# Four blocks through two buffers for the weights of a gated expert layer, in place of a shared weight page

## The chip, the cores and the metric

The kernel runs on one core of one Trainium2 chip. The metric is the device time of an execution in microseconds; of the kernel before there are three runs. One more execution was profiled, and all rows below come from it. Engines are called by what they do: TensorE (PE in the rows, PEld for its weight loads), VectorE (DVE), ScalarE (ACT), GpSimd (POOL) and SyncE (SP), which here issues nearly all DMAs and runs the barrier between stages.

## The reference

The reference is a chain of blocks on 2048 tokens of 128 features. Each is an attention, a state-space mixer or a feed-forward layer, added to the running x. The layer that matters here, `L1_ffn`, appears twice, on both sides of `L1_attn`:

```
x = x + 0.5 * _L1_ffn_ref(_layernorm(x), router_w, gate_w, gate_b, up_w, up_b, down_w, down_b)
x = x + _L1_attn_ref(_layernorm(x), ...)
x = x + 0.5 * _L1_ffn_ref(_layernorm(x), ...)
```

It has 8 experts with 256 hidden features each. Every expert computes `(silu(x @ gate + gate_b) * (x @ up + up_b)) @ down + down_b`; a softmax router keeps the two largest of 8 probabilities, and the outputs are summed with them. The kernel computes all 8 experts for all tokens. Another layer, `L3_ffn`, also appears twice, at the two ends of the last block: a small attention and then 8 experts of 512 hidden features with a relu, all weighted by a softmax.

## The kernel before, in words

After some setup the kernel runs `L0Ffn`, `L0Attn` and `L0Ffn` over all tokens, with DRAM between them. The second `L0Ffn` ends in two passes over batches of 8 experts (class `Experts`), whose weights SP loads into two buffers of 768 KB, expert by expert (line 1782); GpSimd gathers rows ahead of them and adds results into DRAM behind them (line 1801).

Then comes the loop of line 3070: four groups of 512 tokens, and for each group 14 stages in a row: L1Ffn, L1Attn, L1Ffn, L2Ffn, L2Project, L2Delta, L2Mix, L2Ffn (`to_l3`), L3Ffn, L3Mamba, L3Mlp, L3Attention, L3Mlp, L3Ffn (`in_l3`). At its end `Stream.swap` (line 158) puts x aside for its way to DRAM and takes the next group's x. The order of the work is written out by hand: each engine has its own instruction stream, and within a stage they wait for each other by semaphores. Every stage ends in `Kit.end` (line 108): each engine drains and reports to SP; SP waits for the four others, clears the stage's semaphores and lets all go. So a stage begins on all engines at once and ends with the slowest of them, SP included.

Stage tiles lie in one region of SBUF, the arena, which each stage lays out anew through `Arena`. Weights lie in one of two places: "resident", loaded once (line 3045), and "page", a region of 8192 columns of 128 partitions that is loaded anew. `load_page` (line 3174) issues four DMAs on SP's queue; `page_loaded` (line 3183) makes SP wait for them. The page first holds what the first layers need. Ahead of the last passes over the L0 experts it is loaded with the weights of L1Ffn (`to_l1`, line 3056), at the fourth stage of each group with the `L3f_tiles` of L3Ffn (line 3073; waited for at line 3076, four stages on), and in the last stage of each group with L1Ffn's again:

```
                    if name == "sp" and n == page_to_l1:
                        used = -(-dram["weights_L1f"].shape[1] // (2 * P))
                        eng.wait_ge(kit.sem("down_done"), used)
                        load_page(kit, eng, dram["weights_L1f"])
                        page_loaded(kit, eng)
```

Here SP waits until as many of L3Ffn's 32 units are done as have had their weights in the columns that are overwritten (6304 columns, 25 units).

`L1Ffn` and `L3Ffn` share `Norm`, `Router` and `Mlp`. `Norm` (line 264) runs on VectorE and GpSimd while TensorE does 24 matmuls of no use but to stay warm (line 311); then TensorE turns the result (line 314) and ScalarE copies it to `nT` (line 320). The router's matmuls follow (line 451). `Mlp.tensor` (line 347) goes over units of 128 hidden features, 16 in L1Ffn: `up(u)` is one matmul with the gate's weights (line 353) and one with the up weights (line 355), `down(u)` four matmuls back to token rows (line 366). TensorE runs `up(u + 1)` ahead of `down(u)`. ScalarE applies the function with the gate's bias (line 395), VectorE adds the up bias and multiplies (line 410), and after every second unit VectorE adds the expert's output to x (line 532). Each matmul shows as two or more rows in the trace, since it is in float32.

Of the kernel before, what the change touches and what calls it, by code (L numbers as in the profile page):

```python
# [29 lines left out]
P = 128  # L30
D = 128
# [11 lines left out]
class Own:  # L43


    def __init__(self, eng, sem):
        self.eng, self.sem, self.n = eng, sem, 0
# [276 lines left out]
class Mlp:  # L324
# [5 lines left out]


    def __init__(self, kit, mem, src, units, per, kind, func, first, down, second=None, bias1=None, bias2=None,
                 use=None, extra=None, tag=""):
        self.k, self.src, self.U, self.per, self.kind, self.func = kit, src, units, per, kind, func
        self.first, self.second, self.down = first, second, down
        self.bias1, self.bias2, self.use, self.extra, self.tag = bias1, bias2, use, extra, tag
        self.a = [mem(GT) for _ in range(2)]
        self.h = [mem(GT) for _ in range(2)]
        self.E = units // per
# [7 lines left out]
    def tensor(self, pe, aside={}):  # L347
        k, nc = self.k, self.k.nc

        def up(u):  # L350
            if u >= 2:
                pe.wait_ge(self.s("h_ready"), u - 1)
            ins = nc.tensor.matmul(k.bank[u % 2][:, :], self.first(u), self.src[:, :], start=True, stop=True)  # L353
            if self.kind == "gated":
                ins = nc.tensor.matmul(k.bank[2 + u % 2][:, :], self.second(u), self.src[:, :], start=True, stop=True)  # L355
            ins.then_inc(self.s("up_ready"), 1)

        def down(u):
# [13 lines left out]
            ins.then_inc(self.s("down_done"), 1)  # L372

        up(0)
        for u in range(self.U):
            if u + 1 < self.U:
                up(u + 1)
            down(u)
            if u in aside:
                aside[u](pe)  # L380
# [156 lines left out]
class L1Ffn:  # L537


    def __init__(self, kit):  # L540
        self.k = kit
        mem = Arena(kit)
        self.norm = Norm(kit, mem, kit.x, 1e-5)
        self.router = Router(kit, mem, kit.nT, "L1f_", True, 0.5)
        self.mlp = Mlp(kit, mem, kit.nT, 16, 2, "gated", ACT.Silu,
                       first=lambda u: kit.row("L1f_gate", u * P, (u + 1) * P),
                       second=lambda u: kit.row("L1f_up", u * P, (u + 1) * P),
                       down=lambda u: kit.row("L1f_down", u * D, (u + 1) * D),
                       bias1=lambda u: kit.row("L1f_gate_b", u, u + 1),
                       bias2=lambda u: kit.row("L1f_up_b", u, u + 1), use=self.router.use)  # L550

    def tensor(self, pe):
        self.norm.tensor(pe, self.k.bank[7])
# [15 lines left out]
        self.norm.gpsimd(pool)  # L569

    def sync(self, sp):
        pass

# [2432 lines left out]
def build(nc, dram, out, columns, width):  # L3006
    with ExitStack() as ctx:
        kit = Kit(nc, ctx, columns, width)
        const = Constants(kit)
        binarised, of_l1, of_l2, of_l3 = Binarise(kit), PrepL1(kit), PrepL2(kit), PrepL3(kit)  # L3010
# [3 lines left out]
        l0_ffn, l0_attn = L0Ffn(kit, dram), L0Attn(kit)  # L3014
        chain = [(l0_ffn, dram["x"], y[0]), (l0_attn, y[0], y[1]), (l0_ffn, y[1], y[2])]

        l1_ffn, l1_attn, l2_ffn, l3_ffn = L1Ffn(kit), L1Attn(kit, of_l1), L2Ffn(kit, binarised), L3Ffn(kit)
        s2, s3 = L2State(kit, of_l2), L3State(kit, of_l3)
        to_l3 = [l1_ffn, l1_attn, l1_ffn, l2_ffn, L2Project(kit, s2), L2Delta(kit, s2), L2Mix(kit, s2), l2_ffn]
        in_l3 = [l3_ffn, L3Mamba(kit, s3), L3Mlp(kit, s3, "m", False), L3Attention(kit, s3),  # L3020
                 L3Mlp(kit, s3, "a", True), l3_ffn]
        stages = to_l3 + in_l3
        page_to_l3 = 3
        page_to_l1 = len(stages) - 1
        block = ctx.enter_context(nc.Block())

        def whole(eng, name, method):

            kit.stage = 0
            kit.own = {name: Own(eng, kit.own_sems[name])} if name in kit.own_sems else {}  # L3030
            if name == "sp":
                page_loaded(kit, eng)
            else:
                eng.wait_ge(kit.base_in, 16)
            kit.end(eng, name)
            method(const)(eng)
            kit.end(eng, name)

            def load_rest():

                n = width["resident"]
                step = (n - BASE + WEIGHT_DMAS - 1) // WEIGHT_DMAS
                for i in range(WEIGHT_DMAS if name == "sp" else 0):
                    a, b = BASE + i * step, min(n, BASE + (i + 1) * step)
                    eng.dma_start(kit.W["resident"][:, a:b], dram["weights_resident"][:, a:b])\
                        .then_inc(kit.weights_in, 16)

            def prepare():

                if name != "sp":  # L3050
                    eng.wait_ge(kit.weights_in, 16 * WEIGHT_DMAS)
                for stage in (binarised, of_l1, of_l2, of_l3):
                    method(stage)(eng)
                    kit.end(eng, name)

            def to_l1():

                if name == "sp":
                    load_page(kit, eng, dram["weights_L1f"])

            for n, (stage, a, b) in enumerate(chain):
                stage.run(eng, name, method, a, b, n_ext, load_rest if n == 0 else None,
                          to_l1 if n == len(chain) - 1 else None)
                if n == 0:
                    prepare()
            stream = Stream(kit, y[2], out)
            if name == "sp":
                page_loaded(kit, eng)
            stream.begin(eng, name)
            with eng.Fori(0, GROUPS) as g:  # L3070
                for n, stage in enumerate(stages):
                    if name == "sp" and n == page_to_l3:
                        load_page(kit, eng, dram["weights_L3f"])
                    method(stage)(eng)
                    if name == "sp" and n == len(to_l3) - 1:
                        page_loaded(kit, eng)
                    if name == "sp" and n == page_to_l1:

                        used = -(-dram["weights_L1f"].shape[1] // (2 * P))
                        eng.wait_ge(kit.sem("down_done"), used)  # L3080
                        load_page(kit, eng, dram["weights_L1f"])
                        page_loaded(kit, eng)
                    kit.end(eng, name)
                stream.swap(eng, name, g)
            stream.finish(eng, name)
# [32 lines left out]
def pack(i):  # L3118

    def tiles(a, cols):  # L3120
        n = a.shape[0] // P
        return a.reshape(n, P, cols).transpose(1, 0, 2).reshape(P, n * cols)

    def spread(a):
# [5 lines left out]
        "ones": np.ones((P, P), np.float32),  # L3130
        "minus_half": np.full((P, 8), -0.5, np.float32),
        "iota8": spread(np.arange(8, dtype=np.float32)),
        "L1f_gate": i["L1_ffn_gate_w"].transpose(1, 0, 2).reshape(P, -1),
        "L1f_up": i["L1_ffn_up_w"].transpose(1, 0, 2).reshape(P, -1),
        "L1f_down": tiles(i["L1_ffn_down_w"].reshape(-1, D), D),
        "L1f_gate_b": i["L1_ffn_gate_b"].reshape(-1, P).T,
        "L1f_up_b": i["L1_ffn_up_b"].reshape(-1, P).T,
        "L1f_down_b": i["L1_ffn_down_b"],
# [9 lines left out]
    for page, prefixes in PAGES.items():  # L3148
        mine = [n for n in w if n.startswith(prefixes)] if prefixes else \
            [n for n in w if not any(p and n.startswith(p) for p in PAGES.values())]  # L3150
        at, parts = 0, []
        for name in mine:
            a = w[name]
            columns[name] = ("page" if prefixes else "resident", at, a.shape[0], a.shape[1])
            if a.shape[0] < P:
# [9 lines left out]
PAGES = {  # L3165
    "first": ("L0f_", "L0a_", "L2f_w", "L3a_diff", "L3a_reach", "L2a_fir_long_pe", "below_", "token_parts", "iota256",
              "mask_neg", "head_rows"),
    "L1f": ("L1f_gate", "L1f_up", "L1f_down"),
    "L3f": ("L3f_tiles",),
    "resident": (),  # L3170
}
# [30 lines left out]
```

## Time and profile before

| | us |
|---|---|
| three runs, median (lowest to highest) | 4060.29 (4054.2 to 4066.76) |
| the profiled execution | 4073.22 |
| its span, first to last instruction | 4071.4 |
| TensorE matmuls, busy | 2918.7 (72%) |
| TensorE weight loads, busy (beside matmuls) | 2000.1 (49%) |
| VectorE, busy | 1896.3 (47%) |
| ScalarE, busy | 1186.2 (29%) |
| GpSimd, busy | 480.4 (12%) |

The mean granted TensorE clock was 0.818 of its full speed. The shares are averages over stages with different limits, so they say little about one stage. The chain of waits is of more use: it goes back from the last instruction, at each step to what released it. "Issue" in it is time in which the engine waited for nothing that the profile shows. A name with a q (SPq, DVEq) is an engine's own queue: semaphore, branch, drain and DMA-issuing instructions.

### The profile page before, as it was taken

The page shows a single profiled execution, that of the slowest core. Times are in us where ns is not written, and L with a number is a line of the kernel's source. Part 1 is how long each engine was busy: PE and PEld are TensorE (multiplying, and loading weights), DVE is VectorE, ACT ScalarE, POOL GpSimd, SP SyncE. Part 2 cuts the span into 40 slices and gives each one's busy share as a digit, 9 for nine tenths or more (in the row PEclk, how much of TensorE's full clock was granted, in tenths as well). Part 3 has the DMA queues.
Part 4 walks back from the last instruction along what each step waited for, and adds up shares of the span by engine and source line. Part 5 has one row for each costly group of instructions (what it writes and reads, how often), then busy time and mean ns, then how long its engine had stood idle before and what let it go on. Part 6 is the DMA issues. An engine that isn't in the chain of part 4 may idle for free.

```text
span 4071.4 us, 55034 instructions
## 1 busy us (share of the span) xinstructions
PE 2918.7 (72%) x21448; PEld 2000.1 (49%) x21504; DVE 1896.3 (47%) x5237; ACT 1186.2 (29%) x2070; POOL 480.4 (12%) x484
## 2 busy tenths in 40 slices
PE   4254676526759877686887868868787796887768
PEld 3144454325525655463464545525564562565545
DVE  3833554582374434426553352475425427442442
ACT  2012454201243122423322333242132434322242
POOL 0043211005230100001210000031000003010000
PEclk8577888757879689888886988978698897977988
DMA  3032000105201000010100000101000010100001
GB/s 117 16 95 73 11 5 10 38 0 149 56 0 42 2 1 1 1 38 1 42 2 0 1 1 1 38 0 43 1 1 1 1 38 1 42 2 1 1 1 38
DMA packets 48601, 92.65 MB, mean 23 GB/s; under 512 B 4160, under 2 KB 36928, under 8 KB 46272
## 3 DMA queue, kind: packets, MB, share of 16 engines
q1 hardware_dynamic: 37104, 80.54, 5.6%
q0 software_dynamic: 11264, 8.92, 1.5%
q8 instruction: 156, 2.56, 0.3%
q14 instruction: 77, 0.63, 0.1%
HBM read 78.70 MB, written 12.32 MB: 22 GB/s over the span
## 4 chain that ended last, share of the span: by engine, by line
PE 57%; DVE 21%; ACT 8%; DMA 5%; issue 4%; POOL 2%; SPq 1%; DVEq 1%; POOLq 1%; ACTq 0%; another core or an unknown queue 0%
PE bank L366 10%; PE bank L353 10%; PE bank L311 3%; DMA between<-x_out 3%; DVE arena L1738 2%; PE bank L355 2%; DVE arena L983 2%; DMA between<-arena 1%; PE bank L2063 1%; PE bank L1830 1%; ACT arena L1317 1%; PE bank L1831 1%; PE bank L1840 1%; DVE arena L1684 1%; PE bank L2793 1%
## 5 line engine op out<-in xcount | busy, mean ns | idle before, releaser
L366 PEld LDWEIGHTS bank<-weights_page,arena 128*128 128x128 f32 x3200 | 421.2, 193 | 202.5 <-issue 169.2
L366 PE MATMUL bank<-weights_page,arena 128*128 128x128 f32 x3200 | 427.6, 278 | 9.8 <-DVE arena L410 5.4
L353 PE MATMUL bank<-nT,weights_page 128*128 128x512 f32 x800 | 428.3, 620 | 0.0
L311 PE MATMUL bank<-ident_bf 128*128 128x256 bf16 x1440 | 247.3, 351 | 192.6 <-SPq L115 170.7
L302 POOL TENSOR_TENSOR arena<-arena,weights_sb 128x4 f32<-128x4 f32 x64 | 64.6, 1009 | 2411.6 <-DVE arena L288 1859.7
L532 DVE SCALAR_TENSOR_TENSOR x_res<-bank,arena,x_res 128x128 f32<-128x128 f32 x512 | 143.7, 343 | 349.5 <-PE bank L366 349.5
L311 PEld LDWEIGHTS bank<-ident_bf 128*128 128x128 bf16 x1440 | 175.9, 125 | 257.1 <-issue 203.7
L390 ACT ACTIVATE arena<-bank,weights_sb 128x512 f32<-128x512 f32 x288 | 197.7, 687 | 287.9 <-PE bank L353 287.2
L892 PE MATMUL bank<-arena,weights_sb 128*128 128x512 f32 x128 | 109.4, 950 | 135.8 <-DVE arena L993 135.8
L320 ACT COPY nT<-bank 128x512 f32<-128x512 f32 x60 | 35.1, 585 | 560.6 <-PE bank L314 560.6
L410 DVE SCALAR_TENSOR_TENSOR arena<-bank,weights_page,arena 128x512 f32<-128x512 f32 x128 | 96.1, 750 | 172.8 <-ACT arena L395 156.9
L395 ACT ACTIVATE arena<-bank,weights_page 128x512 f32<-128x512 f32 x128 | 87.8, 686 | 215.1 <-PE bank L355 215.1
L355 PE MATMUL bank<-nT,weights_page 128*128 128x512 f32 x288 | 148.3, 597 | 0.0
L353 PEld LDWEIGHTS bank<-nT,weights_page 128*128 128x128 f32 x800 | 128.6, 199 | 18.4 <-issue 16.5
L1336 ACT ACTIVATE arena<-bank 128x512 f32<-128x512 f32 x192 | 108.5, 596 | 66.5 <-PE bank L1196 62.6
L892 PEld LDWEIGHTS bank<-arena,weights_sb 128*128 128x128 f32 x128 | 27.8, 270 | 202.2 <-DVE arena L993 202.2
L1415 DVE TENSOR_REDUCE arena<-bank 128x2 f32<-128x512 f32 x128 | 82.8, 686 | 84.6 <-PE bank L1156 84.6
L1893 DVE TENSOR_TENSOR arena<-arena,bank 128x256 f32<-128x256 f32 x128 | 53.9, 421 | 142.3 <-PE bank L1840 56.5
L1862 ACT COPY arena<-bank 128x256 f32<-128x256 f32 x32 | 11.9, 372 | 357.0 <-PE bank L1818 357.0
L1661 PE MATMUL bank<-arena,weights_sb 128*128 128x48 f32 x64 | 21.2, 431 | 131.2 <-DVE arena L1684 127.1
L1801 POOL DMA_INDIRECT between<-arena x64 | 99.7, 1558 | 102.2 <-DMA between<-arena 59.4
L983 DVE TENSOR_TENSOR_SCAN arena<-arena 128x514 f32<-128x514 f32 x64 | 108.7, 1699 | 0.3
(525 smaller groups left out, 5897.9 us busy)
## 6 DMA issues: line engine op xcount, KB each, us to landing
arena<-L_experts SPq DMA_DIRECT2D x32, 768.0 KB, 4.5
weights_page<-weights_L3f SPq DMA_DIRECT2D x16, 1024.0 KB, 8.6
weights_page<-weights_L1f SPq DMA_DIRECT2D x20, 788.0 KB, 6.9
x_next<-between SPq DMA_DIRECT2D x18, 256.0 KB, 2.9
weights_sb<-weights_resident SPq DMA_DIRECT2D x7, 609.5 KB, 8.0
between<-x_out SPq DMA_DIRECT2D x12, 256.0 KB, 2.4
weights_page<-weights_first SPq DMA_DIRECT2D x4, 678.0 KB, 9.8
n_and_scores<-arena SPq DMA_DIRECT2D x8, 288.0 KB, 2.4
```

What stands on the lines that cost most here:

```text
L311: nc.tensor.matmul(bank[:, 0:2 * P], k.identb[:, 0:P], k.identb[:, 0:2 * P], start=True, stop=True)
L353: ins = nc.tensor.matmul(k.bank[u % 2][:, :], self.first(u), self.src[:, :], start=True, stop=True)
L355: ins = nc.tensor.matmul(k.bank[2 + u % 2][:, :], self.second(u), self.src[:, :], start=True, stop=True)
L366: ins = nc.tensor.matmul(out, self.h[u % 2][:, t * P:(t + 1) * P], self.down(u), start=(i == 0 and t == 0), stop=last and not self.extra, ...
L390: nc.scalar.activation(self.h[u % 2], k.bank[u % 2][:, :], self.func, **kw)\
L395: nc.scalar.activation(self.a[u % 2], k.bank[u % 2][:, :], self.func, **kw)\
L410: ins = nc.vector.scalar_tensor_tensor(self.h[u % 2], k.bank[2 + u % 2][:, :], self.bias2(u), self.a[u % 2], ALU.add, ALU.mult)
L532: ins = nc.vector.scalar_tensor_tensor(k.x[:, t, :], y[:, t * D:(t + 1) * D], self.probs[:, t, e:e + 1], k.x[:, t, :], ALU.mult, ALU.add)
L892: nc.tensor.matmul(b[4][:, :], k.w("ident"), self.hc[(n - 1) % 2], start=(n == 1), stop=(n == self.N), skip_group_check=True).then_inc(k.s ...
L983: nc.vector.tensor_tensor_scan(self.h[n % 2].rearrange("p b s -> p (b s)"), self.a[n % 3].rearrange("p b s -> p (b s)"), self.v[n % 3].rea ...
L1336: nc.scalar.activation(self.pT[n % 2][:, i * 4 * P:(i + 1) * 4 * P], b[3 + i][:, :], ACT.Exp)\
L1801: nc.gpsimd.indirect_dma_start(dst, bass.IndirectOffsetOnAxis(ap=self.idx[:, c:c + 1], axis=0), self.out[:, j, h, :], None, compute_op=ALU ...
```

## The change

L1Ffn no longer reads its weights from the page. They are laid out in DRAM unit by unit (gate, up and down tile of 128 columns each: a `UNIT` of 384 columns), and SP loads them during the stage in four blocks of four units (1536 columns, 768 KB, one DMA each) into two buffers in the arena. The first two are issued as soon as the stage begins; the third waits until four units' down-projections are done, the fourth until eight are. TensorE waits for a block ahead of its first unit. The two biases, which lay in the page, become resident, as does the bias of the down-projection: 160 columns. The page is loaded once with `L3f_tiles`, at the place where L1Ffn's weights were loaded before the loop, and never again; the loads and waits inside the loop go.

```
 class L1Ffn:
+    UNIT, BLOCK = 3 * P, 4
+    def __init__(self, kit, weights):
+        self.k, self.weights = kit, weights
         mem = Arena(kit)
+        self.block = [mem(self.BLOCK * self.UNIT) for _ in range(2)]
+
+        def part(u, i):
+            at = u % self.BLOCK * self.UNIT + i * P
+            return self.block[u // self.BLOCK % 2][:, at:at + P]
...
-                       first=lambda u: kit.row("L1f_gate", u * P, (u + 1) * P),
-                       second=lambda u: kit.row("L1f_up", u * P, (u + 1) * P),
-                       down=lambda u: kit.row("L1f_down", u * D, (u + 1) * D),
+                       first=lambda u: part(u, 0), second=lambda u: part(u, 1), down=lambda u: part(u, 2),
...
+    def arrives(self, pe, u):
+        if u % self.BLOCK == 0:
+            c = u // self.BLOCK
+            pe.wait_ge(self.k.sem(f"block_in{c % 2}"), 16 * (c // 2 + 1))
...
     def sync(self, sp):
-        pass
+        n = self.BLOCK * self.UNIT
+        for c in range(16 // self.BLOCK):
+            if c >= 2:
+                sp.wait_ge(self.k.sem("down_done"), self.BLOCK * (c - 1))
+            sp.dma_start(self.block[c % 2], self.weights[:, c * n:(c + 1) * n])\
+                .then_inc(self.k.sem(f"block_in{c % 2}"), 16)
...
 class Mlp:
         def up(u):
+            if self.arrives:
+                self.arrives(pe, u)
             if u >= 2:
                 pe.wait_ge(self.s("h_ready"), u - 1)
...
-            def to_l1():
+            def to_l3():
                 if name == "sp":
-                    load_page(kit, eng, dram["weights_L1f"])
+                    load_page(kit, eng, dram["weights_L3f"])
...
             with eng.Fori(0, GROUPS) as g:
-                for n, stage in enumerate(stages):
-                    if name == "sp" and n == page_to_l3:
-                        load_page(kit, eng, dram["weights_L3f"])
+                for stage in stages:
                     method(stage)(eng)
-                    if name == "sp" and n == len(to_l3) - 1:
-                        page_loaded(kit, eng)
-                    if name == "sp" and n == page_to_l1:
-
-                        used = -(-dram["weights_L1f"].shape[1] // (2 * P))
-                        eng.wait_ge(kit.sem("down_done"), used)
-                        load_page(kit, eng, dram["weights_L1f"])
-                        page_loaded(kit, eng)
                     kit.end(eng, name)
                 stream.swap(eng, name, g)
...
-        "L1f_gate": i["L1_ffn_gate_w"].transpose(1, 0, 2).reshape(P, -1),
-        "L1f_up": i["L1_ffn_up_w"].transpose(1, 0, 2).reshape(P, -1),
-        "L1f_down": tiles(i["L1_ffn_down_w"].reshape(-1, D), D),
+        "L1f_units": np.stack([i["L1_ffn_gate_w"].transpose(1, 0, 2).reshape(P, -1, P),
+                               i["L1_ffn_up_w"].transpose(1, 0, 2).reshape(P, -1, P),
+                               tiles(i["L1_ffn_down_w"].reshape(-1, D), D).reshape(P, -1, D)], 2).reshape(P, -1),
...
-    "L1f": ("L1f_gate", "L1f_up", "L1f_down"),
+    "L1f": ("L1f_units",),
```

## Rows read from the trace of the kernel before

**Rows 1.** The page: the chain that ended last, by engine.
```profile
PE 57%; DVE 21%; ACT 8%; DMA 5%; issue 4%; POOL 2%; SPq 1%; DVEq 1%; POOLq 1%; ACTq 0%; another core or an unknown queue 0%
```

**Rows 2.** Waits of SP: who waited for what, us in total, times, longest.
```profile
SPq L3185 <- DMA weights_page<-weights_L1f: 37.4, 4, 9.4
```

**Rows 3.** SP's drains, 1824 to 1828 us: count, ns (min/median/max), first and last start.
```profile
L111 SPq DRAIN  x2: 7/7/7, 1824.4 to 1826.3; - x2
```

**Rows 4.** Chain of waits between the first two groups: start, us, what.
```profile
1824.87 0.86 DVEq L111
1825.73 0.02 SPq L114
...
1827.42 4.34 issue
1831.76 4.84 PE bank L311 x24
```

**Rows 5.** The loop's line: TensorE's branches in the run, SP's at 1827 to 1830.
```profile
L3070 PEldq COMPARE_BRANCH  x4: 79/3855/4500, 1827.7 to 4066.8; - x4
...
L3070 SPq COMPARE_BRANCH  x1: 45/45/45, 1828.9 to 1828.9; - x1
```

**Rows 6.** Fourth stage: the barrier in the chain; the page's DMAs and their landing.
```profile
1268.20 0.15 SPq L115
...
L3180 SPq DMA_DIRECT2D weights_page<-weights_L3f x4: 340/426/702, 1268.6 to 1269.9; - x4
...
DMA to landing us min/median/max: 5.4/8.5/11.5
```

**Rows 7.** Windows, third group's two L2Ffn: length, busy of each engine, clock, DMA share, GB/s.
```profile
2769.90:2786.10 16.20, 13.85 (x76) 9.37 (x76) 3.23 (x14) 4.62 (x6) 1.01 (x1) 0.96 0.65 259
...
2942.30:2958.60 16.30, 14.47 (x76) 9.94 (x76) 3.23 (x14) 4.62 (x6) 1.01 (x1) 0.91 0.00 1
```

**Rows 8.** Line 1782 at a pass's head: two expert loads and their landings.
```profile
L1782 SPq DMA_DIRECT2D arena<-L_experts x2: 333/333/333, 997.2 to 997.7; - x2
...
DMA to landing us min/median/max: 4.4/5.2/6.0
```

**Rows 9.** Chain of waits, head of the third stage (L1Ffn), first group.
```profile
1214.33 0.20 SPq L115
...
1220.25 1.07 PE bank L451 x8
```

**Rows 10.** Chain of waits in that stage: down(3), down(4) and up(8).
```profile
1235.48 0.89 PE bank L366 x8
...
1238.09 0.89 PE bank L366 x8
...
1244.20 0.86 PE bank L353 x2
```

**Rows 11.** Chain of waits, experts of the second L0Ffn: the first load, the last unit.
```profile
919.52 11.17 DMA arena<-L_experts
...
981.20 0.05 DVE arena L1893
```

**Rows 12.** Line 139 at 1828 to 1830 us: the load of x_next and its landing.
```profile
L139 SPq DMA_DIRECT2D x_next<-between x1: 404/404/404, 1828.3 to 1828.3; - x1
...
DMA to landing us min/median/max: 4.3/4.3/4.3
```

**Rows 13.** Line 362, TensorE's second wait before a down-projection, in the run.
```profile
L362 PEldq EVENT_SEMAPHORE  x96: 51/51/51, 1097.9 to 4055.6; - x96
```

**Rows 14.** Line 3180 at 917 to 920 us: the page's DMAs ahead of the experts.
```profile
L3180 SPq DMA_DIRECT2D weights_page<-weights_L1f x4: 367/429/688, 917.2 to 918.5; - x4
...
DMA to landing us min/median/max: 4.2/6.9/10.0
```

**Rows 15.** Windows: the third stage (L1Ffn) in the first two groups.
```profile
1214.30:1268.20 53.90, 50.19 (x240) 32.29 (x240) 27.02 (x89) 13.56 (x20) 1.03 (x1) 0.96 0.00 1
1966.90:2023.00 56.10, 52.23 (x240) 33.13 (x240) 27.11 (x89) 13.56 (x20) 1.02 (x1) 0.94 0.00 1
```

More of the change, by code:

```diff
@@ L332, in __init__ @@
     def __init__(self, kit, mem, src, units, per, kind, func, first, down, second=None, bias1=None, bias2=None,
-                 use=None, extra=None, tag=""):
+                 use=None, extra=None, tag="", arrives=None):
         self.k, self.src, self.U, self.per, self.kind, self.func = kit, src, units, per, kind, func
@@ L336, in __init__ @@
         self.bias1, self.bias2, self.use, self.extra, self.tag = bias1, bias2, use, extra, tag
+        self.arrives = arrives
         self.a = [mem(GT) for _ in range(2)]
@@ L537 @@
 class L1Ffn:
-    def __init__(self, kit):
-        self.k = kit
+    UNIT, BLOCK = 3 * P, 4
+    def __init__(self, kit, weights):
+        self.k, self.weights = kit, weights
         mem = Arena(kit)
+        self.block = [mem(self.BLOCK * self.UNIT) for _ in range(2)]
+        def part(u, i):
+            at = u % self.BLOCK * self.UNIT + i * P
+            return self.block[u // self.BLOCK % 2][:, at:at + P]
         self.norm = Norm(kit, mem, kit.x, 1e-5)
@@ L545, in __init__ @@
         self.mlp = Mlp(kit, mem, kit.nT, 16, 2, "gated", ACT.Silu,
-                       first=lambda u: kit.row("L1f_gate", u * P, (u + 1) * P),
-                       second=lambda u: kit.row("L1f_up", u * P, (u + 1) * P),
-                       down=lambda u: kit.row("L1f_down", u * D, (u + 1) * D),
+                       first=lambda u: part(u, 0), second=lambda u: part(u, 1), down=lambda u: part(u, 2),
                        bias1=lambda u: kit.row("L1f_gate_b", u, u + 1),
-                       bias2=lambda u: kit.row("L1f_up_b", u, u + 1), use=self.router.use)
+                       bias2=lambda u: kit.row("L1f_up_b", u, u + 1), use=self.router.use, arrives=self.arrives)
+    def arrives(self, pe, u):
+        if u % self.BLOCK == 0:
+            c = u // self.BLOCK
+            pe.wait_ge(self.k.sem(f"block_in{c % 2}"), 16 * (c // 2 + 1))
     def tensor(self, pe):
@@ L3015, in build @@
         chain = [(l0_ffn, dram["x"], y[0]), (l0_attn, y[0], y[1]), (l0_ffn, y[1], y[2])]
-        l1_ffn, l1_attn, l2_ffn, l3_ffn = L1Ffn(kit), L1Attn(kit, of_l1), L2Ffn(kit, binarised), L3Ffn(kit)
+        l1_ffn, l1_attn, l2_ffn, l3_ffn = L1Ffn(kit, dram["weights_L1f"]), L1Attn(kit, of_l1), L2Ffn(kit, binarised), L3Ffn(kit)
         s2, s3 = L2State(kit, of_l2), L3State(kit, of_l3)
-        to_l3 = [l1_ffn, l1_attn, l1_ffn, l2_ffn, L2Project(kit, s2), L2Delta(kit, s2), L2Mix(kit, s2), l2_ffn]
-        in_l3 = [l3_ffn, L3Mamba(kit, s3), L3Mlp(kit, s3, "m", False), L3Attention(kit, s3),
+        first_half = [l1_ffn, l1_attn, l1_ffn, l2_ffn, L2Project(kit, s2), L2Delta(kit, s2), L2Mix(kit, s2), l2_ffn]
+        second_half = [l3_ffn, L3Mamba(kit, s3), L3Mlp(kit, s3, "m", False), L3Attention(kit, s3),
                  L3Mlp(kit, s3, "a", True), l3_ffn]
-        stages = to_l3 + in_l3
-        page_to_l3 = 3
-        page_to_l1 = len(stages) - 1
+        stages = first_half + second_half
         block = ctx.enter_context(nc.Block())
@@ L3054, in prepare @@
                     kit.end(eng, name)
-            def to_l1():
+            def to_l3():
                 if name == "sp":
-                    load_page(kit, eng, dram["weights_L1f"])
+                    load_page(kit, eng, dram["weights_L3f"])
             for n, (stage, a, b) in enumerate(chain):
                 stage.run(eng, name, method, a, b, n_ext, load_rest if n == 0 else None,
-                          to_l1 if n == len(chain) - 1 else None)
+                          to_l3 if n == len(chain) - 1 else None)
                 if n == 0:
```

## The prediction

> **What bounds the kernel now.** I read the page's summary and chain first, then SP's waits, then the chain of waits where the weight page is reloaded, and last the stages of the gated layer. The span is 4071.4 us, inside an execution of 4073.2 us; the median of three runs is 4060.3, so I work the changes out on the profiled execution and put their sum on the median. 57% of the chain is TensorE, 21% VectorE and only 5% DMA [rows 1]: transfers matter only where one of them ends last, and the reader should look for exactly those places.
>
> The reload of the page at the end of each group looks like one. SP waits 37.4 us, four times about 9.4, for weights_L1f at line 3185 [rows 2]. But the stage does not end on SP. In the first pass its drain, which follows that wait, stands at 1824.4 [rows 3], while VectorE drains until 1825.73, and only then is the barrier complete [rows 4]. SP had 1.3 us to spare; its idle time costs nothing. After the swap come 4.34 us of "issue" before TensorE's first matmul of the next group [rows 4]. In that time TensorE sits in the loop's compare-and-branch: 3.9 us by the median, 4.5 at most, 0.08 where the loop is left [rows 5].
>
> **The change part by part.**
>
> *The reload at the group's end goes*: four loads of 788 KB, their issues on SP, and the waits of lines 3080 and 3082. What is late next is VectorE's drain, which the page does not touch. Gain 0; the bounds are 0 and the 37.4 us of the wait. I take 0, since the chain names VectorE.
>
> *The load of the tile weights in each group goes* (line 3073), with the wait at line 3076. It is issued at the head of the fourth stage, lands 11.5 us after the last of its four issues [rows 6], and is asked for four stages later, so it costs nothing now. Nor did it slow the engines beside it: the fourth stage with the load, at 259 GB/s and a granted clock of 0.96, took 16.20 us, and the same code four stages later without it 16.30 us at 0.91 [rows 7]. Gain 0; the pair puts a load's effect on its neighbours at -0.1 us a stage, with the clock mixed in.
>
> *Blocks 0 and 1 at the head of each L1Ffn stage* (8 stages). The trace has this very pattern: expert weights, two DMAs of 768 KB issued 0.5 us apart at a stage's head, landed 4.4 and 6.0 us after their issues [rows 8]. In the fourth stage SP's first issue comes 0.4 us after its clear of the barrier (1268.6 against 1268.20) [rows 6]. So in the third stage, cleared at 1214.33, block 0 lands at 1214.3 + 0.4 + 4.4 = 1219.1. The first matmul that reads it can start when the router's matmuls end, 1220.25 + 1.07 = 1221.3 [rows 9]. It is 2.2 us early, hidden by the norm and TensorE's 24 warming matmuls; with no cover it would cost the 4.8 us up to its landing. Block 1 lands near 1214.3 + 0.9 + 6.0 = 1221.2. Units repeat every 1238.09 - 1235.48 = 2.61 us, and unit 8 starts at 1244.20 [rows 10], so unit 4, the first to read block 1, starts at 1244.2 - 4 x 2.61 = 1233.8. Cost 0.
>
> *Blocks 2 and 3.* SP waits for four units' down-projections, then reloads buffer 0. The fourth, down(3), starts at 1235.48 and takes 0.89; unit 8, which reads block 2, starts at 1244.20 [rows 10]. That is 7.8 us for a landing of 4.4: 3.4 to spare. Block 3, from down(7) to unit 12, has the same. Behind SP's last wait stands only its arrival at the barrier, eight units before the end. Cost 0. The worst landing of an expert load on the chain, 11.17 us, had a page ahead of it [rows 11]; landing so late, each block would cost 3.4 us.
>
> *At the group's head* the output write and the load of x_next stand ahead of the blocks on SP's queue. SP takes the branch at 1828.9 in 45 ns [rows 5], so it issues block 0 near 1829.3. x_next, issued at 1828.3, lands 4.3 us later, at 1832.6 [rows 12]; block 0 follows by the 0.5 + 6.0 - 4.4 = 2.1 us that lay between the two expert landings, at about 1834.7. TensorE's warming ends at 1831.76 + 4.84 = 1836.6 [rows 4], and turning, router and first unit come after. Cost 0.
>
> *The added wait on TensorE* stands before units 0, 4, 8 and 12; queued behind it are the unit's two up-projections, for which ScalarE and VectorE would wait. Where two waits meet, the trace shows one as an instruction of 51 ns on TensorE's queue, 96 times at line 362 [rows 13]: at every second down-projection from down(4) on. Yet down(4), at 1238.09, takes the same 0.89 us as down(3), which has none [rows 10]. Three such waits in 8 stages give 1.2 us as the upper end, 0 as the lower; I take 0, by that pair.
>
> *Before the loop* the page loaded ahead of the last experts becomes 4.19 MB of tiles in place of 3.23 MB. Here a transfer does end last: the first expert's weights, issued behind the page, landed 11.17 us later, on the chain, and TensorE's work runs on from there to 981.20, where VectorE's last piece leads to the final two adds [rows 11]. What the page adds comes through in full. The tiles' page landed 1269.9 + 11.5 - 1268.6 = 12.8 us after its first issue [rows 6], the old one 918.5 + 10.0 - 917.2 = 11.3 [rows 14]: 1.5 us more. By bytes, 0.97 MB at 0.79 MB in 2.1 us is 2.6. I take 2.0, between them; cover elsewhere there is none.
>
> *Resident weights* grow by 160 columns, 80 KB, 0.2 us at the same rate, in a transfer under the choosing of experts. Cost 0, at most 0.2.
>
> The sum is +2.0 us, from +1.4 (the lower page term less the 0.1 of rows 7) to +4.0 (2.6 + 1.2 + 0.2): 4075 us for the profiled execution, 4062.3, or 4062, on the median.
>
> **The rivals.** *Code loading at the loop's head.* The block loads meet the time in which the engines fetch the loop's first instructions. For it: the branch's 3.9 us is on the chain in three groups, and TensorE's warming behind it too [rows 4, 5]. Against it: the output write and x_next share that time already. A landing of 4.4 us holds 2.1 of transfer, so the blocks begin to flow between 1829.3 and 1831.6, when most of the fetch is done. If both blocks' 2 x 2.1 us went ahead of what is left of it, three groups would cost 12.6 us: 4074.9, slower. It decides from 3.4 us lost in each group. If the two share by turns, at most the overlap, 1831.8 - 1829.3 = 2.5 us, is doubled: 7.5 us in three groups, 4070 at most, still no change.
> The Trainium skill (DMA: Bandwidth & Descriptors, Queues, rings and completion order) has each DMA engine take turns between the queue rows that have work, a packet at a time; by it the sharing is the one that holds. No row here shows a block load and the fetch together at the loop's head.
>
> *Late blocks.* At 11.2 us of landing, block 0 would be 0.4 + 11.2 - 7.0 = 4.6 us late and blocks 2 and 3 3.4 each: 11.4 x 8 = 91 us, 4153, slower. It needs a landing over 6.6 us for block 0, or 7.8 for the later ones; rows 8 say 4.4.
>
> *The end wait was real.* If SP did hold the barrier, up to 37 us go: 4025. Rows 3 and 4 speak against it.
>
> *The clock.* The same stage took 53.9 us at 0.96 and 56.1 at 0.94 [rows 15], and the three runs range from 4054 to 4067. The change alters nothing that stands before a fall of the clock; the sum of such draws moves a median by some microseconds, rarely by 12.
>
> **How the numbers follow.** A measurement of this kernel can tell about 0.3%, 12 us, from no change: 4048 to 4072.5. The forecast has 0.72, sharing by turns 0.07, the fetch put off in full 0.08, late blocks 0.03, the end wait 0.04, draws of the clock beyond 12 us 0.06, evenly to both sides. Slower is 0.08 + 0.03 + 0.03 = 0.14, faster 0.04 + 0.03 = 0.07, the same 0.79. The range runs from 4050, the forecast with a lucky clock, to 4076, which takes in the fetch put off in full.
>
> **What would show it.** Right: unit 8's up-projection follows down(6) without a gap; TensorE waits for no DMA in the gated layer; the group's last barrier falls when VectorE has drained; blocks land 4.4 and 6 us after their issues; the first expert load behind the page takes 12.7 to 13.8 us. Wrong: a branch over 4.5 us on TensorE at the loop's head, a first up-projection later than 8 us after the barrier in the third stage, or a last barrier of a group that falls right behind VectorE's last work and not behind its drain.

## The result, and the profile after

Over 20 runs each, the changed kernel took 4071.73 us in the median (4055.67 to 4093.95) and the kernel before 4059.6 (4037.14 to 4074.79). The ratio is 1.0033, with a 95% interval of 1.0017 to 1.0049: slower by 12 us, between 7 and 20. The profiled execution took 4069.48 us, with a span of 4067.7. That is less than the 4071.4 of the profiled execution before, so one pair of profiles does not show this difference as a total. It can only be looked for in the pieces. The same kernel before gave means of 4072.6, 4075.3 and 4069.0 us in the three later sessions, against 4058.7 in these 20 runs; so below, times are compared only within a session.

First the page of the changed kernel: the span, the engines' busy time, and the chain by engine [rows 1].

```profile
span 4067.7 us, 55050 instructions
PE 2914.9 (72%) x21448; PEld 1996.5 (49%) x21504; DVE 1896.1 (47%) x5237; ACT 1186.0 (29%) x2070; POOL 480.9 (12%) x484
...
PE 56%; DVE 22%; ACT 8%; DMA 5%; issue 4%; POOL 2%; SPq 1%; POOLq 1%; DVEq 1%; ACTq 0%; another core or an unknown queue 0%
...
arena<-L_experts SPq DMA_DIRECT2D x32, 768.0 KB, 4.5
arena<-weights_L1f SPq DMA_DIRECT2D x32, 768.0 KB, 4.4
...
weights_page<-weights_L3f SPq DMA_DIRECT2D x4, 1024.0 KB, 8.7
```

The first line of engines gives busy us, share and instructions. The last three lines count DMA issues, with KB each and median time to landing. The 20 loads of weights_L1f into the page are gone, and 32 block loads have come, landing in 4.4 us. Of the 16 loads of the tiles 4 are left.

The chain of waits in the third stage of the first group is the one to hold against [rows 9, 10] (start, us, what). Lines have moved: 454 is the router's, 369 the down-projection, 356 the first up-projection.

```profile
1206.86 0.20 SPq L115
...
1212.98 1.07 PE bank L454 x8
...
1228.21 0.89 PE bank L369 x8
...
1230.82 0.89 PE bank L369 x8
...
1236.04 0.89 PE bank L369 x8
1236.93 0.86 PE bank L356 x2
```

These are down(3), down(4), down(6) and up(8). down(6) ends at 1236.93, and up(8), the first reader of block 2, starts at 1236.93. From down(3) to down(4) are 2.61 us, as before. In the whole execution no engine is seen waiting for a block. The block loads of that stage, and the first two at the head of the second group, by their line, with time from issue to landing (shortest, median, longest):

```profile
L591 SPq DMA_DIRECT2D arena<-weights_L1f x4: 328/328/432, 1207.2 to 1239.6; - x4
...
DMA to landing us min/median/max: 4.0/4.5/6.0
...
L591 SPq DMA_DIRECT2D arena<-weights_L1f x2: 420/824/1227, 1818.1 to 1819.4; - x2
...
DMA to landing us min/median/max: 6.8/7.0/7.3
```

In the third stage the blocks land as the expert weights of [rows 8] do. At the group's head they take 6.8 to 7.3 us (up to 7.5 in the whole run), so block 0 is there by 1818.1 + 7.3 = 1825.4, and TensorE reads it only after the warming, the turning and the router, which end at 1827.9: 2.5 us to spare. One of the two issues held SP for 1227 ns. Now the chain between the first two groups, against [rows 4], and TensorE's branches at the loop's line, against [rows 5].

```profile
1813.68 0.86 DVEq L111
1814.54 0.02 SPq L114
...
1816.23 4.26 issue
```

```profile
L3088 PEldq COMPARE_BRANCH  x4: 79/3808/4289, 1816.4 to 4063.2; - x4
```

VectorE's drain ends the group as before. The branch takes 3.8 us by the median and 4.3 at most, where it took 3.9 and 4.5 without any block load beside it. But the two hardly met. The branch between these groups ends near 1816.4 + 4.0 = 1820.4, and of the 357 DMA packets between 1819 and 1820 us 354 are under 2 KB, so they are those of the output write and of x_next; a block's rows are 6 KB. At the other two heads it is the same: the bulk of the blocks flowed after the branch.

The eight L1Ffn stages were taken as windows; of that view only the line of sums is shown, first of the kernel before, then of the changed one:

```profile
sum 450.00, PE 407.40 PEld 261.23 DVE 216.29 ACT 113.59 POOL 8.14; mean PE 50.93 PEld 32.65 DVE 27.04 ACT 14.20 POOL 1.02
sum 450.00, PE 407.31 PEld 260.79 DVE 216.43 ACT 113.59 POOL 8.15; mean PE 50.91 PEld 32.60 DVE 27.05 ACT 14.20 POOL 1.02
```

They take 450.0 us in both, with TensorE busy for 407 us in both and its granted clock between 0.92 and 0.97 in both, though 32 blocks flow in one and none in the other. This is one execution of each.

One piece did grow. The chain at the head of the experts' first pass in the second L0Ffn, against [rows 11]:

```profile
912.97 14.23 DMA arena<-L_experts
...
927.34 1.19 PE bank L1850 x2
```

The first expert's weights land 14.23 us after their issue, and 11.17 before: 3.06 us more, on the chain. That layer's passes as windows (length, busy time of PE, PEld, DVE, ACT and POOL with counts, granted clock, DMA share, GB/s):

```profile
916.60:996.40 79.80, 49.48 (x272) 43.70 (x272) 18.77 (x57) 15.24 (x40) 40.28 (x32) 0.82 0.53 148
910.10:992.70 82.60, 49.59 (x272) 43.60 (x272) 18.64 (x57) 15.24 (x40) 40.29 (x32) 0.81 0.53 155
992.70:1067.20 74.50, 48.41 (x272) 42.63 (x272) 18.94 (x57) 15.24 (x40) 40.13 (x32) 0.82 0.44 114
```

The first line is the first pass before, 79.8 us; the two others are the passes of the changed kernel. So 3 us have a place, and the other 9 of the measured 12 had none yet.

### The profile page after: what moved, and what is told of

Its sections match the earlier page's. It is cut to its first block, busy times and chain, and to the rows that moved or that the text cites. A ratio compares the mean times of both kernels' runs of the same rounds, so it can differ in the third digit from the quotient of the medians.

```text
span 4067.7 us, 55050 instructions
## 1 busy us (share of the span) xinstructions
PE 2914.9 (72%) x21448; PEld 1996.5 (49%) x21504; DVE 1896.1 (47%) x5237; ACT 1186.0 (29%) x2070; POOL 480.9 (12%) x484
## 4 chain that ended last, share of the span: by engine, by line
PE 56%; DVE 22%; ACT 8%; DMA 5%; issue 4%; POOL 2%; SPq 1%; POOLq 1%; DVEq 1%; ACTq 0%; another core or an unknown queue 0%
PE bank L369 10%; PE bank L356 10%; PE bank L311 3%; DMA between<-x_out 3%; PE bank L358 3%; DVE arena L1758 2%; DVE arena L1003 2%; DMA between<-arena 2%; PE bank L2083 1%; DVE arena L1704 1%; PE bank L314 1%; PE bank L2813 1%; ACT arena L939 1%; ACT arena L1337 1%; PE bank L1248 1%
## 5 line engine op out<-in xcount | busy, mean ns | idle before, releaser
L311 PE MATMUL bank<-ident_bf 128*128 128x256 bf16 x1440 | 236.7, 341 | 190.1 <-SPq L115 168.7
L369 PEld LDWEIGHTS bank<-weights_page,arena 128*128 128x128 f32 x2176 | 287.4, 194 | 134.5 <-issue 118.3
L356 PE MATMUL bank<-nT,weights_page 128*128 128x512 f32 x544 | 293.9, 626 | 0.0
L369 PE MATMUL bank<-weights_page,arena 128*128 128x128 f32 x2176 | 289.9, 278 | 3.8 <-DVE arena L416 3.8
L393 ACT ACTIVATE arena<-bank,weights_sb 128x512 f32<-128x512 f32 x288 | 197.7, 687 | 287.7 <-PE bank L356 287.0
L413 DVE SCALAR_TENSOR_TENSOR arena<-bank,weights_sb,arena 128x512 f32<-128x512 f32 x128 | 96.1, 751 | 175.2 <-ACT arena L398 159.2
L369 PEld LDWEIGHTS bank<-arena 128*128 128x128 f32 x1024 | 132.9, 191 | 67.7 <-issue 52.0
L398 ACT ACTIVATE arena<-bank,weights_sb 128x512 f32<-128x512 f32 x128 | 87.8, 686 | 218.1 <-PE bank L358 218.0
L369 PE MATMUL bank<-arena 128*128 128x128 f32 x1024 | 136.4, 276 | 5.9 <-DVE arena L413 5.4
L356 PE MATMUL bank<-nT,arena 128*128 128x512 f32 x256 | 136.1, 614 | 0.0
L358 PE MATMUL bank<-nT,arena 128*128 128x512 f32 x256 | 133.2, 602 | 0.0
```

What stands on the lines that cost most here:

```text
L311: nc.tensor.matmul(bank[:, 0:2 * P], k.identb[:, 0:P], k.identb[:, 0:2 * P], start=True, stop=True)
L393: nc.scalar.activation(self.h[u % 2], k.bank[u % 2][:, :], self.func, **kw)\
L398: nc.scalar.activation(self.a[u % 2], k.bank[u % 2][:, :], self.func, **kw)\
L413: ins = nc.vector.scalar_tensor_tensor(self.h[u % 2], k.bank[2 + u % 2][:, :], self.bias2(u), self.a[u % 2], ALU.add, ALU.mult)
```

## The experiments

My theories were these. A: the wider page ahead of the experts is the price of the change, some 3 us, and all else is free. B: the blocks cost the missing 9 us in the gated layer, in waits or in their weight on other engines. C: the missing part is no cause at all but draws of TensorE's clock, or a delay ahead of the loop moves those draws. D: the missing page traffic or the place of the code costs it.

Since C speaks of the clock, I read every run together with its mean granted clock, of which each timed run has one. The unchanged kernel was timed in each of three sessions. Over their 176 runs of the whole kernel, time falls by 3.57 us for each 0.001 of mean clock (95%: 3.29 to 3.84). Single runs differ by about 10 us (standard deviation), but only by 4.4 about that line. "At equal clock" below means the distance between two such lines with a common slope, within one session; its 95% bound is about 3 us for 12 runs. It holds what a kernel loses at the same clock, and not what it would lose by having a lower one. That is looked for in the mean clocks themselves.

The draws can be seen in the trace of the changed kernel. These windows are the same stage, L2Delta, in the second and the third group:

```profile
2069.30:2135.60 66.30, 57.16 (x1060) 49.78 (x1060) 32.74 (x100) 9.35 (x29) 10.43 (x16) 0.80 0.01 2
2811.70:2885.00 73.30, 64.02 (x1060) 54.92 (x1060) 33.03 (x100) 9.31 (x29) 10.43 (x16) 0.71 0.01 2
```

The work is the same to the last instruction. At a granted clock of 0.80 it takes 66.3 us and at 0.71 it takes 73.3, far more than the 3 us that are looked for.

**The wider page alone (page_wide).** The kernel before, with this behind the page's load ahead of the experts, and SP's later wait widened to five DMAs:

```
+                    w = dram["weights_L1f"].shape[1]
+                    eng.dma_start(kit.W["page"][:, w:PAGE], dram["weights_L3f"][:, w:PAGE]).then_inc(kit.page_in, 16)
```

> The kernel before, with one thing of the change: ahead of the second passes of the experts the page gets 1888 columns more (a fifth DMA of 0.97 MB), so that 4.19 MB stand ahead of the first expert's weights. Theory A (the wider page is the term that was too small, and the rest of the change is free): the first expert load takes about 14 us instead of 11.2, and the kernel is 3 us slower than before. Theory B (the four blocks cost something in the gated layer): also 3 us here, and the other 9 to 10 of the change's 12 us are missing. Theory C (a delay ahead of the loop alone shifts how the granted clock falls on the stages): here already 10 us or more.

Its chain at that place and its first pass:

```profile
922.58 13.77 DMA arena<-L_experts
...
919.20:999.80 80.60, 47.94 (x272) 42.24 (x272) 18.62 (x57) 15.27 (x40) 40.29 (x32) 0.82 0.56 158
```

The load took 2.6 us more than before. The timed ratio was 1.0023 (1.0001 to 1.0046), and at equal clock the kernel was 3.5 us slower (0.6 to 6.4), which agrees with A's 3 us. The plain means differ by 6.2 us, with 6 as bound, so they cannot tell 3 from 10.

**The blocks with the old page traffic (blocks_only).** The changed kernel, with 3.2 MB ahead of the experts, and with the two loads and waits inside the loop put back:

```
+                    if name == "sp" and n == 3:
+                        load_page(kit, eng, dram["weights_L3f"])
                     method(stage)(eng)
+                    if name == "sp" and n == 7:
+                        page_loaded(kit, eng)
+                    if name == "sp" and n == len(stages) - 1:
+                        eng.wait_ge(kit.sem("down_done"), -(-WAS // (2 * P)))
+                        load_page(kit, eng, dram["weights_L3f"][:, 0:WAS])
+                        page_loaded(kit, eng)
```

> The change, with the page's traffic of before put back: 3.2 MB ahead of the experts, the tiles' load in each fourth stage, and 3.2 MB and the wait for it at the end of each group's last stage (with columns of the tiles as data, so the last layer's first groups of columns are the same bytes). What is left of the change is the streaming of the four blocks, the biases' place and TensorE's added waits. Theory A: within 2 us of before. Theory B: 9 to 10 us slower than before. Theory C (clock): no forecast of its own, but a lower mean granted clock would go with a longer time.

The ratio was 1.0016 (0.9993 to 1.0039): the plain means differ by 1.8 us, at equal clock it is 4.2 (1.3 to 7.1). The first fits A, but its bound is 6.6 us. The second lies above A's 2 us and under B's 9 to 10. It also lies where the next two kernels and page_wide lie: all four, timed together, are 3.5 to 4.2 us slower than before at equal clock, blocks_only with the old 3.2 MB ahead of the experts, page_wide and held with 4.2 MB, page_late with none there. Their distances to each other are under 1 us, with a bound of 3.6. So the whole times of these four do not show that the page is the cost; that rests on the trace of its load, and on in_loop below.

**No streaming (held).** The changed kernel with two blocks in a region of their own, loaded once; units 8 to 15 read the weights of units 0 to 7, and the block loads and TensorE's waits are left out:

```
...
-            at = u % self.BLOCK * self.UNIT + i * P
-            return self.block[u // self.BLOCK % 2][:, at:at + P]
+            at = u % (2 * self.BLOCK) * self.UNIT + i * P
+            return self.held[:, at:at + P]
```

> The change without its streaming: two blocks lie in a region of their own, loaded once beside the resident weights; units 8 to 15 of the gated layer use the weights of units 0 to 7, which leaves the work the same and the values not. No weight is loaded in the loop; the wide page stays ahead of the experts. Theory A: the time of the change as it is less 0, that is 3 us slower than before. Theory B: 9 to 10 us faster than the change, about 3 us slower than before. If the 12 us stay, they are in neither the blocks nor their waits: then in the missing page traffic or in how the code lies (theory D).

The ratio was 1.0006 (0.9980 to 1.0031); at equal clock 3.7 us slower than before (0.8 to 6.6). With no block loads and no block waits the cost is about what theory A says, and the first expert load took 14.3 us. B predicted that about 9 us would come back against the changed kernel, which at equal clock is 4.5 slower than before in two other sessions (below): by that 0.8 came back, inside the bounds.

**The page in halves behind the experts' loads (page_late).** The changed kernel, with this in each of the two passes behind the eighth expert's load, in place of the load ahead of them:

```
+                    eng.dma_start(kit.W["page"][:, bass.ds(i * (PAGE // 2), PAGE // 2)],
+                                  dram["weights_L3f"][:, bass.ds(i * (PAGE // 2), PAGE // 2)])\
+                        .then_inc(kit.page_in, 16)
```

> The change, with the tiles' page loaded in two halves of 2.1 MB, each at the end of one of the two last passes of experts, behind the eighth expert's load, instead of whole ahead of the first. All theories: the first expert load falls from 14.2 us to about 4.5, TensorE starts there some 8 us earlier (its gathered rows come at about 925 - 917 = 8 us, so 6 to 8 us are to be had). Theory A: 6 to 8 us faster than the change, 3 to 5 us faster than before. Theory B: still 2 to 5 us slower than before. If the half pages slow the adds at the end of each pass (3.3 us each now), up to 5 us a pass are lost again.

It was no gain: ratio 1.0006 (0.9983 to 1.0029), at equal clock 3.9 us slower than before (1.0 to 6.8), where A had 3 to 5 us faster. The expert load left the chain, but GpSimd's adds into DRAM came in its place. The chain of its first pass and the page's DMAs:

```profile
971.19 7.85 DMA between<-arena
...
981.64 3.27 DMA between<-arena
...
L3077 SPq DMA_DIRECT2D weights_page<-weights_L3f x2: 347/348/348, 969.5 to 1048.8; - x2
...
DMA to landing us min/median/max: 8.9/9.1/9.3
```

The half page was issued at 969.5. The add that ran beside it took 7.85 us and the one after it 3.27. The adds follow one another, so the 4.6 us stay. In the second pass too one add beside the half page was waited for 7.8 us. The first pass took 78.8 us and the second 79.4, against 82.6 and 74.5 in the changed kernel. The last sentence of the expectation had named this.

**The page in the loop, none ahead of the experts (in_loop).** The changed kernel without the load ahead of the experts, and with the tiles' load of the kernel before, which [rows 7] showed to be free. SP's wait for the page ahead of the loop goes too:

```
-                stage.run(eng, name, method, a, b, n_ext, load_rest if n == 0 else None,
-                          to_l3 if n == len(chain) - 1 else None)
+                stage.run(eng, name, method, a, b, n_ext, load_rest if n == 0 else None, None)
...
+                    if name == "sp" and n == 3:
+                        load_page(kit, eng, dram["weights_L3f"])
                     method(stage)(eng)
+                    if name == "sp" and n == 7:
+                        page_loaded(kit, eng)
```

> The change, with the tiles' page loaded as before at the head of each group's fourth stage and waited for four stages later, and nothing loaded ahead of the last passes of experts. The first expert load falls from 14.2 us to about 4.5, and the first pass of experts from 82.6 to about 76.6 us, which is what the same pass of the first L0Ffn took, where no page stood ahead. Theory A (the page ahead of the experts is the whole price of the change): 6 us faster than the change and 3 faster than before. Theory B (the blocks cost 9 us or so in the gated layer): still 3 to 6 us slower than before. Theory C (the clock's draws): the loads' difference shows in the pass of experts, and the rest goes with the mean granted clock of each run.

This one is faster than both: 4063.29 us in the median, where the kernel before had 4077.28 in the same session, with a ratio of 0.9976 (0.9960 to 0.9992). At equal clock it is 5.7 us faster than before (2.6 to 8.8) and 8.9 faster than the changed kernel of that session (5.3 to 12.4). The chain at the head of its first pass, and its two passes:

```profile
923.86 4.81 DMA arena<-n_and_scores,arena
...
929.86 1.22 PE bank L1850 x2
...
921.00:996.50 75.50, 47.93 (x272) 42.20 (x272) 18.63 (x57) 15.28 (x40) 40.31 (x32) 0.84 0.45 114
996.50:1071.60 75.10, 47.66 (x272) 41.98 (x272) 18.64 (x57) 15.27 (x40) 40.13 (x32) 0.84 0.45 113
```

The expert load has left the chain and the gather of rows ends last. TensorE's first up-projection comes 929.86 - 921.00 = 8.9 us after the pass begins, against 17.2 in the changed kernel. The first pass is 7.1 us shorter than the changed kernel's and 4.3 shorter than before. Some of that is clock: here it was 0.84, with TensorE busy for 47.9 us, there 0.81 with 49.6. Against the changed kernel's repeat, at 0.82 with 48.1 busy, the pass (80.1 us) is 4.6 shorter. So the load of the page ahead of the experts is a cost in both kernels: the change made it larger, and did not need it. My 3 us over before, which took the first L0Ffn's pass (76.6) as its measure, lie inside the bounds of the 5.7, near their edge.

**A loop of nothing but the gated layer (amp_page, amp_blocks).** 56 L1Ffn stages in place of the 14 different ones of each of the four groups; the first with the weights in the page, the second with the blocks, both with 3.2 MB ahead of the experts:

```
-                for n, stage in enumerate(stages):
+                for stage in [l1_ffn] * 14:
```

> A loop of the gated layer alone: 14 L1Ffn stages in each of the four groups, in place of the 14 different ones, with the weights in the page as before and never reloaded. It is the base for the next kernel. By the profiled execution's stages, 55.0 us at the group's head but 58.5 from the second group on, and some 54 for the others: 1076 + 4 x 14 x 54.3 + 3 x 4 + 8 = about 4137 us.

> The same loop of 56 L1Ffn stages, with the weights streamed in four blocks, and the same 3.2 MB ahead of the experts as in the kernel it is compared with. What one stage loses to the streaming shows 56 times instead of 8. Theory A and C (blocks always land in time, the added wait costs nothing): equal to the loop with the page within 5 us, less than 0.1 us a stage. The upper end of the added waits, 0.15 us a stage: 8.6 us slower. Theory B (9 us in 8 stages): 63 us slower.

The medians of 5 runs each are 4139.78 us with the page (4129.02 to 4150.18) and 4138.7 with the blocks (4134.96 to 4147.64). The means are 4138.1 and 4140.1, at the same mean clock of 0.9124. Two lines of the page of the kernel with blocks:

```profile
arena<-weights_L1f SPq DMA_DIRECT2D x224, 768.0 KB, 4.4
...
PE 70%; DVE 11%; ACT 5%; DMA 5%; issue 4%; POOLq 1%; DVEq 1%; POOL 1%; SPq 1%; another core or an unknown queue 0%; ACTq 0%
```

224 blocks were streamed, DMA holds the same 5% of the chain as with the page, and the difference of the means is 2.0 us in 56 stages. With 9.1 and 4.7 us as standard deviations of 5 runs, its bound is about 10 us, or 0.2 us a stage. B's 63 us are excluded; for the 8 stages of the real kernel what is left is between -1 and 2 us. The upper end of the added waits, 0.15 us a stage, is not excluded by it. The 4.2 us at equal clock of the kernel with blocks and old page traffic are therefore at most in part the gated layer's, and the 450.0 us in both profiles above speak against any part.

**The change again, and the kernel before against itself (after_again, null, after_third).** No edits.

> The change itself, on the same chip as the kernel before and the three above, for the granted clock of each run of both. Theory C: time goes with the mean granted clock in both kernels, and at equal clock the change is slower by the 3 us of its page ahead of the experts, not by 12. Theory B: at equal clock it is still 9 to 12 us slower.

> The kernel before itself, timed as if it were a changed one: what a comparison of this size says where nothing differs. Theory C (the first comparison of the change, +12 us or 0.33%, held 3 us of cause and the rest of draws): the interval spans 1, and its middle lies off 1 by up to 0.2%; the time follows the mean granted clock run by run. Were the middle within 0.05% of 1 and the change's at 0.3% again, the 9 us would have a cause that no experiment has named.

> The change once more beside it. Theory C: at equal granted clock 3 us slower than before, as in the run before this one, and the plain ratio anywhere from 0.999 to 1.003. A cause not yet named: 1.003 again, with 9 us or more at equal clock.

The change had ratios of 1.0009 (0.9985 to 1.0033) and 1.0014 (0.9997 to 1.0030), and at equal clock it was 3.2 and 5.9 us slower, each with a bound of 3.1; together 4.5 (2.3 to 6.7). Both ratios' intervals span 1, so it takes the clocks to see it. The kernel before against itself gave 1.0006 (0.9987 to 1.0025), with means 4.0 us apart and 1.2 at equal clock. In these two sessions the change thus is 4.5 us slower, not 12. Theory A's 3 us lie inside those bounds; the 12 us of B do not. Nor did the change lower the clock, as C's second form has it: the mean clocks were 0.8183 against 0.8181 before, and 0.8187 against 0.8188. D is not needed for the 9 us: with the old page traffic put back (blocks_only) the kernel is 4.2 us slower than before, with it gone 4.5.

The first pass of experts, of which each kernel's profile shows one, points the same way. With 3.2 MB ahead it took 79.8 (before), 76.4 (the same kernel again) and 79.7 us (blocks with the old traffic), a mean of 78.6. With 4.2 MB ahead it took 82.6, 80.1 and 83.7 (the change three times), 81.3 (held) and 80.6 (page_wide), a mean of 81.7. With nothing ahead it took 75.5. The means are 3.0 us apart, but passes of one kind scatter by 3.4 to 3.6 us. The load itself is steadier: 11.2, 11.2 and 11.4 us behind 3.2 MB, and 14.2 three times, 14.3 and 13.8 behind 4.2 MB.

## Why the prediction was right or wrong

The measured 4071.7 us lie in the range of 4050 to 4076, and just under the 4072.5 from which the prediction would have called it slower. But the interval of the ratio, 1.0017 to 1.0049, does not span 1, so the likeliest case, 4062 and no change that can be told, did not come in the first comparison. That the range held is in part luck. The sum was +2.0 us, and the range reached 4076 only to take in a code fetch put off in full, which did not happen; what came in its place were 3 us of page and a rest that is tied to no part of the change.

*The reload at the group's end gains nothing.* Right: the chain has VectorE's drain before the barrier in both kernels. *The tiles' load in the loop is free.* Right, and in_loop, which kept it, was the fastest. *Blocks 0 and 1 are early, blocks 2 and 3 have 3 us to spare.* Right: landings of 4.0 to 6.0 us, up(8) right behind down(6), and 56 stages of streaming equal to 56 without, within 0.2 us a stage. At the group's head the prediction had block 0 landing 5.4 us after its issue, and the two blocks took 6.8 to 7.3; the cover held that too. *The added wait costs nothing.* Nothing contradicts it, but its upper end of 0.15 us a stage lies inside the bound of 0.2.

*The page ahead of the experts.* The mechanism was right and its size too small. I took 2.0 us from bounds of 1.5 (the pages' landings compared) and 2.6 (by bytes); the load took 3.06 us more in the changed kernel, 3.07 and 3.05 in its repeats and 2.6 in page_wide. The 14.2 us also lie outside the 12.7 to 13.8 that I had named as the sign of being right. Both bounds were low. The lower one compared the tiles' page in the fourth stage, with no expert loads or gathers beside it, with the old page that had them: there the tiles took 12.8 us from first issue to last landing, ahead of the experts 912.0 + 12.8 - 910.7 = 14.1. The upper one took the expert weights' 0.79 MB in 2.1 us as the rate, and the 0.97 MB more took 3.06, so they moved more slowly. The next step, that the delay comes through in full, fits the mean of the passes (81.7 against 78.6) within their scatter.

*The rivals.* Code loading put off at the loop's head did not happen: the branch was no longer with the blocks than without. The reason that the prediction gave against it held, since the output write and x_next stand ahead of the blocks, which began to flow when TensorE's branch was nearly over. The Trainium skill (DMA: Bandwidth & Descriptors, Queues, rings and completion order) has each DMA engine take turns between the queue rows that have work, packet by packet. No run here tests that, as the blocks and the fetch hardly met. The late blocks and the end wait did not come.

*The clock's draws.* The prediction had them move a median by some microseconds, rarely by 12. The two repeats put the change at 4.5 us at equal clock, and the first comparison says 12, of 7 to 20. A kernel compared with itself came out 4.0 us apart in its means. So 7 or 8 of the first 12 us are tied to no part of the change. The record shows on which side they arose. The changed kernel's first 20 runs had a mean of 4072.0 us at a mean clock of 0.8187, and its repeats 4078.1 at 0.8183 and 4075.3 at 0.8187: nothing unusual. The kernel before had 4058.7, and 4069.0 to 4075.3 in the three later sessions. It was timed unusually fast that once. That this was a lucky clock is the likeliest reading, but it is argued and not shown: the clocks of those 20 runs are not known, and another chip or hour for a part of them is not excluded.

One thing more stays open. At equal clock blocks_only is 4.2 us slower than before (1.3 to 7.1), without a wider page. Its own expert load took 11.4 us, its first pass 79.7, and the amplified pair, which has the biases in their new place too, leaves the gated layer at most 2 us. No experiment has named the rest. It can be the place of the code, or chance in the 35 runs of before, which all four kernels of that session share.

## What to carry to other kernels

Of a transfer that moves ahead of a critical load, count its bytes on the chain, and ask whether it has to stand there at all: the same page loaded in the loop, in a stage where it was free, turned +4.5 us into -5.7 at equal clock. A semaphore wait of 37 us on a queue's engine is worth nothing if another engine's drain ends the stage. And where single runs scatter by 10 us, time the unchanged kernel again in every session, read each run's time against its granted clock, and repeat a suspected loss many times in one kernel (56 stages instead of 8), before looking for a cause of the last 0.2%.

## What the runs showed of the hardware

An indirect add into DRAM, 3.3 us alone, took 7.85 us beside a 2.1 MB load of SP's queue that landed in 9 us. In the kernel before, the four L2Ffn stages with a page load beside them (250 to 261 GB/s) took 16.1 to 16.8 us at a granted clock of 0.90 to 1.00, and the four without it 16.3 to 17.8 at 0.83 to 0.91: no slowing by the load is seen, with the clock mixed in. The expert load took 11.2 to 11.4 us from issue to landing behind 3.2 MB of page on the same queue, 13.8 to 14.3 behind 4.2 MB, and 4.4 to 6.0 at a pass's head with no page ahead. Over 176 runs the whole kernel's time moves by 3.57 us for each 0.001 of the mean granted clock, and one stage of the same instructions by 7 us between two groups.
